# Rotary products of a small attention moved from GpSimd to VectorE, with a new order of work on four engines

## The edit

The products with cosine and sine are made by VectorE together with the bias, straight from the bank (`rotate`), and GpSimd only subtracts and adds (`combine`), in slots 1 and 2 instead of 3. The buffer `qk0` becomes a second `rt0`. The factor 1 - 2^-23 of the rounding goes from the wide product into one of its own on the narrow reciprocals. The order of several calls changes on all engines.

```diff
-        rt0, qk0 = folded(rots[:, 0, :], (2, 2, 256)), folded(rots[:, 1, :], (2, 2, 256))
+        rt0 = [folded(rots[:, i, :], (2, 2, 256)) for i in range(2)]
 # TensorE
                     if p == 0:
-                        turn_sums(b - 1)
                         first_values(b + 1)
-                        spread_sums(b - 1)
                     if p == 1:
                         project(b + 1, 0)
+                        spread_sums(b - 1)
...
                     turn_heads(P)
+                    if p == 0:
+                        turn_sums(b - 1)
 # ScalarE
                     if p == 0:
                         first_copy(b + 1)
-                        sums_copy(b - 1)
-                        x1_high(b + 1)
+                    if p == 1:
+                        spread_copy(b - 1)
...
                     exps(P + 1)
-                    if p == 1:
-                        hidden_high(b - 2, 0)
+                    if p == 0:
+                        x1_high(b + 1)
...
                     copy_turned(P)
                     if p == 0:
-                        spread_copy(b - 1)
+                        sums_copy(b - 1)
+                    if p == 1:
+                        hidden_high(b - 2, 0)
 # VectorE
-            def add_qk(b, qk):
+            def rotate(b, qk):
...
+                pqk = halves(5)
                 e.wait_ge(p_qk, 2 * b + qk + 1)
                 if b:
                     e.wait_ge(g_rot, 2 * b + qk - 1)
                 for eo in range(2):
-                    inst = e.tensor_scalar(qk0[:, qk, eo, :], halves(5)[:, eo, :], b_qk0[:, 2 * qk + eo:2 * qk + eo + 1],
-                                           None, ALU.add)
+                    inst = e.scalar_tensor_tensor(out=rt0[qk][:, eo, :, :], in0=pqk[:, eo:eo + 1, :].broadcast_to((128, 2, 256)),
+                                                  scalar=b_qk0[:, 2 * qk + eo:2 * qk + eo + 1], in1=rot0[:, eo:eo + 2, :],
+                                                  op0=ALU.add, op1=ALU.mult)
                 inst.then_inc(v_rq, 1)
...
                 e.reciprocal(rs, m).then_inc(*vs.up())
+                e.wait_ge(s_v, vs.n)
+                e.tensor_scalar(rs, rs, 1.0 - 2.0 ** -23, None, ALU.mult).then_inc(*vs.up())
...
-                e.scalar_tensor_tensor(out=x.rearrange("p (n k) -> p n k", k=16), in0=src.rearrange("p (n k) -> p n k", k=16),
-                                       scalar=1.0 - 2.0 ** -23, in1=r3, op0=ALU.mult, op1=ALU.mult).then_inc(*vs.up())
+                e.tensor_tensor(x.rearrange("p (n k) -> p n k", k=16), src.rearrange("p (n k) -> p n k", k=16), r3,
+                                ALU.mult).then_inc(*vs.up())
...
+                    if p == 1:
+                        rotate(b + 1, 0)
                     if p == 7:
                         multiply(b - 1, 0, 0)
                         multiply(b - 1, 0, 1)
+                        first_norm(b + 2)
                     maxima(P + 1)
...
                     if p == 0:
+                        hidden_steps(b - 2, 0)
+                        x1_low(b + 1)
                         hidden_scales(b - 2, 1)
-                        x1_low(b + 1)
                     if p == 1:
-                        add_qk(b + 1, 0)
+                        hidden_steps(b - 2, 1)
                         normal_out(b - 1)
-                        hidden_steps(b - 2, 1)
                         hidden_low(b - 2, 0)
                     if p == 2:
-                        add_qk(b + 1, 1)
+                        rotate(b + 1, 1)
                         add_attention(b - 1)
...
                     if p == 6:
                         gated(b - 1, 0, 0)
                         gated(b - 1, 0, 1)
-                        first_norm(b + 2)
                     if p == 7:
-                        hidden_scales(b - 1, 0)
                         gated(b - 1, 1, 0)
                         gated(b - 1, 1, 1)
+                        hidden_scales(b - 1, 0)
                         invert_sums(b)
-                        hidden_steps(b - 1, 0)
 # GpSimd
-            def rotate(b, qk):
+            def combine(b, qk):
...
                 e.wait_ge(v_rq, 2 * b + qk + 1)
-                for eo in range(2):
-                    e.tensor_tensor(rt0[:, eo], qk0[:, qk, eo:eo + 1, :].broadcast_to((128, 2, 256)), rot0[:, eo:eo + 2, :],
-                                    ALU.mult).then_inc(*po.up())
...
-                    if p == 1 and b == -1:
-                        first_query(1)
-                    if p == 2 and 0 <= b - 2 < B:
-                        rounded(quant_of(b - 2, 2), 128, FFN)
-                    if p == 3:
-                        rotate(b + 1, 0)
-                        if b >= 0:
-                            first_query(b + 2)
-                        rotate(b + 1, 1)
+                    if p == 1:
+                        combine(b + 1, 0)
+                        if b == -1:
+                            first_query(1)
+                        if 0 <= b - 2 < B:
+                            rounded(quant_of(b - 2, 2), 128, FFN)
+                    if p == 2:
+                        combine(b + 1, 1)
+                    if p == 3 and b >= 0:
+                        first_query(b + 2)
```

More of the change, by code:

```diff
@@ L989, in first_query @@
                 e.wait_ge(g_tq, b + 1)
-            def rotate(b, qk):
+            def combine(b, qk):
                 if not 0 <= b < B:
                     return
+                rt = rt0[qk]
                 e.wait_ge(v_rq, 2 * b + qk + 1)
-                for eo in range(2):
-                    e.tensor_tensor(rt0[:, eo], qk0[:, qk, eo:eo + 1, :].broadcast_to((128, 2, 256)), rot0[:, eo:eo + 2, :],
-                                    ALU.mult).then_inc(*po.up())
                 if b >= 1:
                     e.wait_ge(l_rw, 16 * b)
+                e.tensor_tensor(QK0[:, 2 * qk, :], rt[:, 0, 0, :], rt[:, 1, 0, :], ALU.subtract).then_inc(*po.up())
                 e.wait_ge(s_p, po.n)
-                e.tensor_tensor(QK0[:, 2 * qk, :], rt0[:, 0, 0, :], rt0[:, 1, 0, :], ALU.subtract).then_inc(*po.up())
-                e.wait_ge(s_p, po.n)
-                e.tensor_tensor(QK0[:, 2 * qk + 1, :], rt0[:, 0, 1, :], rt0[:, 1, 1, :], ALU.add).then_inc(g_rot, 1)
+                e.tensor_tensor(QK0[:, 2 * qk + 1, :], rt[:, 0, 1, :], rt[:, 1, 1, :], ALU.add).then_inc(g_rot, 1)
                 e.wait_ge(g_rot, 2 * b + qk + 1)
```

## The computation

```python
# first layer, per batch
a = softmax((x + embed[stage]) @ f.T) @ f
q, k, v = split(a @ w_qkv.T + b_qkv)                  # 16 heads of 16
def rot(x):
    xe, xo = x[..., ::2], x[..., 1::2]
    return stack([xe * cos - xo * sin, xe * sin + xo * cos])
q, k = rot(q), rot(k)
x = x + softmax(causal(q @ k.T / 4)) @ v @ w_out.T + b_out
c = x @ W_cat[cat] + b_cat
def fp4(x):                                           # blocks of 16
    scale = maximum(max(abs(block)) / 6, 1e-12)
    return grid(x / scale) * scale
x = x + fp4(silu(fp4(c) @ fp4(w_gate).T) * (fp4(c) @ fp4(w_up).T)) @ fp4(w_down).T
# then the second layer: Laplacian, attention of 16 heads of 64, linear layers, mixture of experts
```

## Baseline

| | before |
|---|---|
| median of 3 runs | 2600.94 us (2600.63 to 2603.47) |
| profiled execution, own time | 2602.19 us |
| its span | 2600.5 us |
| PE, DVE, ACT, POOL busy, share of span | 92%, 71%, 48%, 39% |
| mean granted clock of TensorE | 0.957 |

### Its profile

One profiled execution on the slowest core, in us unless ns is written; L12 is line 12 of the kernel. 1 busy time (PEld: TensorE's weight loads), 2 busy tenths in 40 slices (PEclk: granted clock), 3 DMA queues, 4 the chain that ended last, 5 costly groups with the idle time before them and its releaser, 6 DMA issues.

```text
span 2600.5 us, 54427 instructions
## 1 busy us (share of the span) xinstructions
PE 2389.5 (92%) x18880; PEld 2117.7 (81%) x18880; DVE 1835.6 (71%) x5103; ACT 1259.2 (48%) x3774; POOL 1019.2 (39%) x1078
## 2 busy tenths in 40 slices
PE   3699999999996599999999999799999999999998
PEld 2478787878875478888888887689999999999888
DVE  5567777777765566666666664468868888888666
ACT  1365656656661255555555555333325655555322
POOL 4444544546443254445444554123312222222243
PEclk7699999999997799999999999899999999999999
DMA  3312121212110322211222112221125777777323
GB/s 105 89 50 50 44 56 44 56 44 54 36 30 1 106 50 53 53 46 44 51 53 51 45 46 53 54 66 42 42 70 194 235 232 236 228 236 228 113 75 114
DMA packets 153078, 225.69 MB, mean 87 GB/s; under 512 B 54294, under 2 KB 123174, under 8 KB 142054
## 3 DMA queue, kind: packets, MB, share of 16 engines
q1 hardware_dynamic: 143942, 203.56, 26.9%
q0 software_dynamic: 8864, 18.66, 2.9%
HBM read 159.32 MB, written 27.16 MB: 72 GB/s over the span
## 4 chain that ended last, share of the span: by engine, by line
PE 68%; DVE 9%; issue 9%; ACT 8%; POOL 4%; DMA 1%; SPq 0%; POOLq 0%; ACTq 0%; DVEq 0%
PE bank L55 53%; PE bank L136 7%; PE bank L309 2%; PE bank L1142 2%; ACT P L1323 2%; PE bank L336 1%; PE bank L1183 1%; ACT Ph L579 1%; DVE xe L828 1%; POOL P L1580 1%; ACT PTh L591 1%; ACT L1371 1%; PE bank L419 1%; DVE hb L862 1%; DVE xe L831 1%
## 5 line engine op out<-in xcount | busy, mean ns | idle before, releaser
L1323 ACT ACTIVATE P<-P,mx 128x144 f32<-128x144 f32 x512 | 206.4, 404 | 344.7 <-DVE mx L1424 344.7
L55 PE MATMUL bank<-w2e_hi,hrD_hi 128*128 128x256 f32 x880 | 251.8, 286 | 8.9 <-issue 8.9
L55 PE MATMUL bank<-w2e_lo,hrD_hi 128*128 128x256 f32 x880 | 251.6, 286 | 4.3 <-issue 4.2
L55 PE MATMUL bank<-w2e_hi,hrD_lo 128*128 128x256 f32 x880 | 251.6, 286 | 3.6 <-issue 3.5
L55 PE MATMUL bank<-xD_hi,w1e_lo 128*128 128x256 f32 x880 | 254.9, 290 | 0.0
L55 PE MATMUL bank<-xD_hi,w1e_hi 128*128 128x256 f32 x880 | 250.0, 284 | 0.8 <-issue 0.8
L55 PE MATMUL bank<-xD_lo,w1e_hi 128*128 128x256 f32 x880 | 250.0, 284 | 0.0
L2349 POOL DMA_INDIRECT xE<-d_y,ixs x78 | 111.6, 1431 | 344.5 <-PE bank L136 307.8
L1012 POOL TENSOR_TENSOR xe<-xe 128x704 f32<-128x704 f32 (+3 forms) x64 | 87.1, 1361 | 386.4 <-DVE xe L833 386.1
L1982 ACT ACTIVATE hD<-bank,b1E 128x256 f32<-128x256 f32 x312 | 128.6, 472 | 199.3 <-PE bank L55 191.9
L2053 DVE CAST hrD_hi<-hD 128x512 fp32r<-128x512 f32 x284 | 121.4, 428 | 139.3 <-ACT hD L1982 121.5
(11 more groups left out here) (313 smaller groups left out, 7833.4 us busy)
## 6 DMA issues: line engine op xcount, KB each, us to landing
w1raw<-in_ew SPq DMA_DIRECT2D x39, 1024.0 KB, 6.0
w2raw<-in_ew SPq DMA_DIRECT2D x39, 1024.0 KB
K<-Kn SPq DMA_DIRECT2D x256, 72.0 KB, 2.1
d_ys<-oE SPq DMA_DIRECT2D x39, 256.0 KB
d_rot<-QK SPq DMA_DIRECT2D x16, 512.0 KB, 2.9
Rs<-d_rot SPq DMA_DIRECT2D x64, 128.0 KB, 4.2
Q<-Qn SPq DMA_DIRECT2D x128, 64.0 KB, 2.0
later<-Qn SPq DMA_DIRECT2D x128, 64.0 KB, 2.0
```

The costliest lines, as they stand in the source:

```text
L55: inst = e.matmul(out, l, r, start=k == 0, stop=k == len(pairs) - 1)
L1323: inst = e.activation(P1[t % 2][:, n, :], P1[t % 2][:, n, :], ACT.Exp, bias=mx1[t % 2][:, 2 * g + sg:2 * g + sg + 1], scale=-1.0, accum_ou ...
```

## A guess before measuring

TensorE was taken to bound the steady batches, busy 195.74 of 200 us at full clock. 2601 + 28 (steady batches) - 13 (prologue) = 2616 us, 0.6% slower; 8 times in 10 between 2577 and 2640.

## Measured

Run time went up by 2.3%.

The changed kernel takes 2665.89 us (median of 9 runs, 2656.36 to 2676.53) against 2603.47 us for the kernel before on the same occasions: ratio 1.0234, interval 1.0211 to 1.0257. It is slower by some 61 us, in the forecast direction, and outside the stated range (2577 to 2640).

The account below looks back on a forecast made before the run.

Parts of the forecast that it names:

- Products moved to VectorE: Steady batches: four bias adds of 476 ns become double-width products near 692 ns, about 0.9 us more VectorE work per batch.
- 13 us won in the prologue by early rotation: Prologue: rotating early on VectorE saves about 8 us there and 5 us for batch 0, -13 us.
- Two to three us of new delays per batch, net about 2: Steady batches: reordered VectorE calls cost TensorE 2 to 3 us each, net about 2 us in some 14 batches, +28 us.
- Moving the hidden copy gives the 0.7 us wait back: Steady batches: hidden copy placed behind the copy of the turned heads ends TensorE's 0.7 us wait per batch for ScalarE.
- The small scale multiplications add some 0.3 us: VectorE, steady batches: the new small scale multiplications add some 0.3 us.
- The rotation ahead of the maxima: Slot 1, VectorE: exponentials, copy and values wait for the projection and about 1.4 us of rotation.
- the first-stage normalisation ahead of a maximum: VectorE: two products of 354 ns and a reciprocal now stand ahead of a maximum, part of the 2 to 3 us.
- The other side: VectorE's delays fall into TensorE's queued work, 0.7 us waits go too (10 us): about 2578 us; chance of faster 0.35.

## Looking back

### Why the prediction was right in direction and wrong in size

- **The main cause.** The change made VectorE's list from slot 7 to slot 2 into one chain that TensorE waits for, through three details: the attention output is normalised behind 2.5 us of rounding steps, the first-stage normalisation and the first hidden scales were put where they delay the maxima and exponentials, and a small multiplication was added behind each reciprocal. With the three undone and all the rest of the change kept, the kernel took 2598.90 us, 0.9972 of the kernel before, in place of 1.0234, and the first layer ended at 855.24 us, against 914.45 with the change and 850.81 before it; that the whole is not behind comes from code that is the same in both. Undone one after the other they took 1.4, 1.5 and 1.4 us off a steady batch of 49.8 us; these shares contain what the clock gave back, and hold in this order only. The two calls around slot 7 were put back together, so their own shares are not known.
- **Products moved to VectorE: right.** The prediction gave VectorE 1.4 us for one rotation, and it took 1.40 us. It foresaw 13 us won in the prologue by early rotation; the normalised output of batch 0 came 12.5 us earlier (125.99 against 138.46 us). With the products moved and no call in another place it came 6.9 us earlier (131.52 us), and the kernel was faster: 2587.84 us, ratio 0.9955, with a steady batch at 44.7 us as before.
- **"Two to three us of new delays per batch, net about 2": the step that failed.** A steady batch rose from 44.7 to 49.8 us, 5.1 instead of 2. The prediction counted the calls ahead of the maxima and followed them through the exponentials and the copy of the turned heads to the values product of slot 2. It did not follow the other input of that product: it writes the bank which the normalised output is read from, and the change put this read behind the rounding steps. There TensorE waited 1.1 to 2.3 us in every batch, 1.8 in the mean; in the batch looked at the copy was done 1.0 us before the output. The first of those steps took 1.44 us beside GpSimd's work instead of 0.88 us, which the prediction did not count either.
- **"Moving the hidden copy gives the 0.7 us wait back": it did not.** With the normalised output moved forward alone the wait for the copy was 1.2 us in a batch, and with the three details undone 0.75 us, against 0.69 us before the change. That it hardly shows in the changed kernel is because the wait for the output covers it.
- **The clock was missing from the sum.** TensorE had worked at full clock for all the steady batches. With waits of 1.1 to 2.3 us and of 0.83 us some 4 us apart it dropped to the 1.2 GHz level in each batch, for over 6 us in nine of ten, and the 16 matmuls behind the wait went from 0.86 to 1.51 us. With the wait filled with 18 useless matmuls the clock stayed full, a batch took 47.8 us and the kernel 2637.83 us, ratio 1.0146 instead of 1.0234: about 23 of the 61 us were the clock's. The Trainium skill describes this in "TensorE: Matmul & The Clock Gate", section "HAM oscillation — how this bites in real kernels": waits that recur in a loop make each following piece of work start at the lower clock. The trace agrees that recurring waits do this, but its waits, of at most 2.3 us, are shorter than the 3 to 5 us of that page's example.
- **"The small scale multiplications add some 0.3 us": mis-sized.** There are three per batch, and they took 1.6 us together. Away from GpSimd's work one took 0.19 us. The one in slot 0 took 1.26 us, as it ran beside a GpSimd addition of 1.7 us, and it stood right ahead of the rotation. Putting the factor back into the wide product, with the order around it already mended, brought 2630.40 down to 2598.90 us: 0.6 us per batch at full clock, and the lower clock in three batches of twelve instead of nine. The Trainium skill, "SBUF — State Buffer", section "SBUF: two separate sides", calls the port pair of the two engines an exclusive lock held for a whole instruction. The trace agrees: with the factor still in its own multiplication, that one ended at 547.19 us and GpSimd's addition at 547.15.
- **The rotation ahead of the maxima**, the prediction's chief delay, is real but small once the three details are undone: rotation, exponentials and copy are then the chain to TensorE's wait, that wait is 0.75 us, and at full clock the batch takes 45.2 us, at most 0.5 us more than before, shared with all else that was left. In the changed kernel itself it was not undone by itself. The other delay that the prediction named, the first-stage normalisation ahead of a maximum, is part of the second detail above.
- **The other side**, 2578 us if the 0.7 us waits went as well, came about in no run. The products moved without the order took 2587.84 us, but by the prologue and the end of the layer; their wait of 0.7 us stayed.

The direction was right, and partly by luck. With the prediction's chief delay kept, the rotation ahead of the maxima, and the three details undone, the first layer ended only 4.4 us later than before the change, and the ratio of the whole was 0.9972. Two of those details, the output behind the rounding steps and the size of the small multiplication, were not in its sum.

What stays open: the share of each of the remaining swaps, some 0.9 us per batch together with the clock, and why the unchanged second part of the program took between 1737 and 1759 us in the profiled runs.

### What to carry to other kernels

When calls on one engine change places, list for the next instruction of the bounding engine every semaphore that it waits on, buffer release as well as data, and follow each one through the new order; the one that came early before may come last now. Where TensorE sets the pace at full clock, new waits can also cost clock: here 2.0 of the 5.1 us per batch were the clock's, so the granted clock belongs in the sum. A wait that is gone from the list may only be covered by a longer one. An extra narrow operation costs what the place where it lands makes it cost: price it beside the other engine that works there, not from its mean.

### What was not expected of the hardware

- The granted clock fell to half after waits of 1.1 to 2.3 us and 0.83 us within one batch of 50 us in which TensorE was otherwise busy, in every steady batch looked at. With waits of 1.2 and 0.4 us (output first, slot 7 as before) it fell in nine batches of twelve, with 0.75 and 0.4 us (the factor put back as well) in three of twelve, and before the change, with 0.7 and 0.2 us, in none.
- Useless matmuls made the kernel faster: 18 more per batch, and 2637.83 in place of 2665.89 us.
- A VectorE multiplication of 44 elements took from 0.18 to 1.26 us, by whether GpSimd was inside an operation. With GpSimd's products beside them, VectorE's steps of 704 elements took 1.47 and 0.93 instead of 0.53 us.
